# Scaled weights as 32-bit integers, adapter products in fours, and new orders for all engines

## The chip, the cores and the metric

The kernel runs on one core of a Trainium2 chip. Its time is device microseconds of one execution, of which the median of three runs is given. One further execution was recorded by the hardware profiler; all rows shown come from it, with times in microseconds from the start of its span.

## The reference

There are 16 tiles of 128 rows by 256 columns of x. For tile t an adapter number a is given. Up to layout, the reference computes:

```
y    = x W^T + s[a] (x A[a]^T) B[a]^T                      # 256 columns, adapter rank 16, 8 adapters
q(v) = clip(round(v * 127/max|v|), -128, 127) * max|v|/127 # by row
wq(w)= clip(round(w / mean|w|), -1, 1) * mean|w|           # over the whole matrix
gate = q(y) wq(w_gate)^T ; up = q(y) wq(w_up)^T            # 1024 columns
act  = up * relu(gate)^2
z    = act * rsqrt(mean(act^2) + 1e-6) * norm_w            # by row
out  = x + q(z) wq(w_down)^T
```

## The kernel before, in words

All of it is written out by hand: each of the five engines has one list of instructions, in program order, with waits on semaphores between them. Nothing is planned while it runs, so the order of the work around the change is the order of those lists.

**The head** prepares weights. Two early tiles (0 and 1) get y directly from x, W and their adapter. For the other tiles, eight effective matrices `w_eff` (W plus one adapter's product) are made: TensorE computes a product of 32 rows (`lora`, L1028, two adapters' rows masked to one by `own_rows`, L613), which sits in one of four row groups of the array, into a bank of PSUM, and VectorE adds W to it (`add_weights`, L616). The banks are borrowed from gate, up and z; `lora_ps` says which. In the old order the products are issued as three, two, one, one and one, between the projections of the early tiles.

The three FFN matrices, each in two halves of 128x1024 floats (`ffn_raw`), take four passes: the absolute sum (`sum_abs`, L357 and L619), after which TensorE adds over the partitions (`total`) and VectorE forms mean and inverse (`mean`, L623); then the product with the inverse plus a large constant whose addition rounds (`scale_weights`, L236 and L628); then the constant's removal into bf16 (`round_weights`, L240, L361 and L632); then the clip to -1..1 (`clip`, L244 and L635). These 24 passes are spread over ScalarE, VectorE and GpSimd. Gate and up halves are needed before tile 0's `gate` and `up`, the down halves only before its `down`.

**The stream** takes each tile through the same steps, several tiles in flight:

- TensorE `project(t)` writes y to PSUM; VectorE takes the row's largest value, its step and the inverse (`largest_y`, `step_y`, `inverse_step_y`); ScalarE rounds (`round_y`, L375) to a form whose lower half is the integer in half precision; TensorE turns it (`turn_q1`); ScalarE copies it to bf16 (`keep_q1`, L364).
- TensorE `gate(t)` and `up(t)`, four matmuls each, into banks of which there is one set; ScalarE takes relu and its square (`relu_gate`, L379, `square_relu`, L368); VectorE multiplies by up (`product`, L647); ScalarE sums the squares (`sum_squares`, L382).
- GpSimd multiplies by norm_w (`times_norm`, L248) and takes the root (`norm_root`, L253); VectorE takes the largest value, step and inverse (`largest_z`, `step_z`, `inverse_step_z`); GpSimd rounds (`round_z`, L256; tiles 12 and 14 on ScalarE); TensorE turns (`turn_q2`); ScalarE or VectorE copies to bf16 (`keep_q2`, L372 and L672); TensorE `down(t)`; VectorE scales and adds x (`finish`, L676); SP stores.
- The last tile goes in halves of 512 columns (the functions ending in `_half`).

SP issues all loads at the start (early x and adapters, W, gate, up, then down, norm_w, the rest of x) and one store per tile, which waits for its `finish`. TensorE starts with 14 transposes of an identity (`stay_warm`, L1019) while the first loads are under way.

Of the kernel before, what the change touches and what calls it, by code (L numbers as in the profile page):

```python
# [18 lines left out]
I32 = mybir.dt.int32  # L19
ACT = mybir.ActivationFunctionType  # L20
# [15 lines left out]
def adapter_ffn(nc, x, x_rest, adapter_of, first_in, second_in, gate_wt, up_wt, down_wt, norm_w, out):  # L36
# [15 lines left out]
    with ExitStack() as ctx:  # L52
# [15 lines left out]
        def part_of(parts, t):  # L68
# [56 lines left out]
            for n in ("y_max", "y_step", "y_inv", "inv3", "sum_sq", "norm", "norm_inv", "z_max", "z_step", "z_scale",  # L125
# [14 lines left out]
        lora_ps = [gate_ps[:, 0:HALF], gate_ps[:, HALF:I], up_ps[:, 0:HALF], up_ps[:, HALF:I],  # L140
                   z_bank[:], up_ps[:, 0:HALF], up_ps[:, HALF:I], z_bank[:]]
# [77 lines left out]
        def _(pool):  # L219
# [16 lines left out]
            def scale_weights(n, h):  # L236
                nc.gpsimd.tensor_scalar(ffn_raw[n][h][:], ffn_raw[n][h][:], w_inv[:, n:n + 1], MAGIC, ALU.mult,
                                        ALU.add).then_inc(s_mul[n][h], 1)

            def round_weights(n, h):  # L240
                nc.gpsimd.tensor_scalar(ffn_near[n][h][:], ffn_raw[n][h][:], -MAGIC, 1.0, ALU.add,
                                        ALU.mult).then_inc(s_rnd[n][h], 1)
# [10 lines left out]
            def norm_root(t):  # L253
                nc.gpsimd.tensor_tensor(at(norm, t)[:], at(sum_sq, t)[:], half[:], ALU.pow).then_inc(s_norm, 1)  # L254
# [9 lines left out]

            pool.wait_ge(s_winv, 1)
            scale_weights(0, 1)
            scale_weights(0, 0)
            pool.wait_ge(s_winv, 2)
            scale_weights(1, 0)
            scale_weights(1, 1)  # L270
            pool.wait_ge(s_rnd[2][0], 1)
            clip(2, 0)
            scale_weights(2, 1)
# [3 lines left out]
            pool.wait_ge(s_sq, 1)  # L277
            norm_root(0)
            pool.wait_ge(s_prod, 2)
            times_norm(1)  # L280
            round_z(0)
            round_weights(2, 1)
            pool.wait_ge(s_sq, 2)
            norm_root(1)
# [3 lines left out]
            norm_root(2)  # L288
            times_norm(3)
            round_z(2)  # L290
            pool.wait_ge(s_sq, 4)
            norm_root(3)
            times_norm(4)
            round_z(3)
            pool.wait_ge(s_sq, 5)
            norm_root(4)
            times_norm(5)
            pool.wait_ge(s_sq, 6)
            norm_root(5)
            round_z(4)  # L300
            times_norm(6)
            round_z(5)
            pool.wait_ge(s_sq, 7)
# [3 lines left out]
            pool.wait_ge(s_sq, 8)  # L307
# [4 lines left out]
            pool.wait_ge(s_sq, 9)  # L312
            norm_root(8)
            times_norm(9)
            pool.wait_ge(s_zturn, 7)
            round_z(8)
            pool.wait_ge(s_sq, 10)
# [3 lines left out]
            pool.wait_ge(s_sq, 11)  # L321
            norm_root(10)
            times_norm(11)
            pool.wait_ge(s_zturn, 9)
            round_z(10)
            pool.wait_ge(s_sq, 12)
            norm_root(11)
            times_norm(12)
            pool.wait_ge(s_zturn, 10)
            round_z(11)  # L330
            norm_root(12)
            times_norm(13)
            pool.wait_ge(s_sq, 14)
# [3 lines left out]
            pool.wait_ge(s_sq, 15)  # L337
            norm_root(14)
            round_z(13)
            pool.wait_ge(s_zq, 14)  # L340
# [7 lines left out]
        def _(act):  # L348
# [12 lines left out]
            def round_weights(n, h):  # L361
                nc.scalar.activation(ffn_near[n][h][:], ffn_raw[n][h][:], ACT.Identity, bias=-MAGIC).then_inc(s_rnd[n][h], 1)

            def keep_q1(t):  # L364
                nc.scalar.activation(at(q1_t, t)[:].rearrange("p k t -> p (k t)"), q_ps, ACT.Identity,  # L365
                                     bias=-HALF_BIAS).then_inc(s_q1, 1)
# [5 lines left out]
            def keep_q2(t):  # L372
                nc.scalar.activation(at(q2_t, t)[:], z_ps, ACT.Identity, bias=-HALF_BIAS).then_inc(s_q2, 1)  # L373
# [5 lines left out]
            def relu_gate(t):  # L379
                nc.scalar.activation(at(relu, t)[:], gate_ps[:], ACT.Relu).then_inc(s_relu, 1)  # L380
# [26 lines left out]
            def keep_q2_half(h):  # L407
                nc.scalar.activation(at(q2_t, LAST)[:, cols(h)], last_turned[h], ACT.Identity,
                                     bias=-HALF_BIAS).then_inc(s_last["q2keep"][h], 1)

# [4 lines left out]
            act.wait_ge(s_xa, 1)  # L415
            keep_xa(0)
            act.wait_ge(s_xa, 2)
# [10 lines left out]
            act.wait_ge(s_mul[0][1], 1)  # L428
            round_weights(0, 1)
            round_y(1)  # L430
            act.wait_ge(s_qturn, 1)
            keep_q1(0)
            act.wait_ge(s_ffn[2][0], 16)
            sum_abs(2, 0)
            act.wait_ge(s_qturn, 2)
            keep_q1(1)
            act.wait_ge(s_gate, 1)
            relu_gate(0)
            act.wait_ge(s_mul[1][0], 1)
# [12 lines left out]
            sum_squares(0)
            act.wait_ge(s_qturn, 4)
# [927 lines left out]
```

## Time and profile before

| | |
|---|---|
| median of 3 runs | 96.51 us (95.97 to 98.05) |
| the profiled execution | 96.52 us, span 94.8 us |
| TensorE matmul busy | 82.8 us (87%), 550 instructions |
| VectorE busy | 80.6 us (85%), 234 |
| ScalarE busy | 80.7 us (85%), 131 |
| GpSimd busy | 69.6 us (73%), 65 |
| mean granted TensorE clock | 0.982 |

Busy shares are means over stages of different kind. An engine's gap costs time only where the chain of waits runs through it. The names of engines in the rows are PE (TensorE matmuls), PEld (its weight loads), DVE (VectorE), ACT (ScalarE) and POOL (GpSimd); L and a number is a line of the kernel. Durations of neighbouring instructions on one engine overlap a little in the record, so from one start to the next is often 0.1 us less than a duration.

### The profile page before, as it was taken

Reading aid. Unit: us, or ns where it says so; the run is one execution under the profiler, and the core shown is the slowest. Engines: PE = TensorE matmul, PEld = TensorE weight load, DVE = VectorE, ACT = ScalarE, POOL = GpSimd, SP = SyncE. Lnnn points to the kernel's source line nnn. Section 1 sums busy time; section 2 is a strip of 40 time slices with the busy share of each in tenths; the row PEclk is TensorE's granted clock in tenths of the full one; section 3 lists DMA queues with packets and bytes.
Section 4 is the critical chain, followed back from the end, with each engine's and each line's share of the span. In section 5 each row is a group of like instructions: output and inputs, shape, how many; then the busy total and the mean of one; then the engine's idle time right before and its main releaser. Section 6 shows DMA issues by size and latency. Waiting matters only on the chain.

```text
span 94.8 us, 1746 instructions
## 1 busy us (share of the span) xinstructions
PE 82.8 (87%) x550; PEld 54.9 (58%) x550; DVE 80.6 (85%) x234; ACT 80.7 (85%) x131; POOL 69.6 (73%) x65
## 2 busy tenths in 40 slices
PE   3999994997888989999998999999998979975770
PEld 3996762663453566766856554666674655644430
DVE  1018879669997999999999999999899999999950
ACT  4119797679899999999999999999999999999520
POOL 3100090805799999899999999999899999999100
PEclk9999999589999999999999999999999999999999
DMA  2999988999500000020110010101021012110311
GB/s 42 373 396 415 415 346 312 386 393 356 168 3 7 0 0 0 0 62 15 41 52 3 0 55 7 43 12 59 0 76 38 0 55 62 55 55 5 106 55 55
DMA packets 6138, 10.72 MB, mean 113 GB/s; under 512 B 498, under 2 KB 4594, under 8 KB 6002
## 3 DMA queue, kind: packets, MB, share of 16 engines
q1 hardware_dynamic: 6128, 10.62, 30.8%
q8 instruction: 4, 0.07, 0.3%
q14 instruction: 4, 0.03, 0.1%
q10 hardware_dynamic: 2, 0.00, 0.0%
HBM read 8.52 MB, written 2.10 MB: 112 GB/s over the span
## 4 chain that ended last, share of the span: by engine, by line
ACT 65%; PE 22%; DVE 8%; issue 1%; POOL 1%; POOLq 0%; DVEq 0%
ACT squares L383 17%; ACT square L370 13%; ACT relu L380 13%; ACT q_t L373 9%; ACT y_q L377 5%; ACT q_t L365 4%; PE z_ps L1021 3%; PE up_ps L1032 3%; ACT z_q L388 2%; PE y_ps L1038 2%; PE o_ps L1094 2%; PE y_ps L1049 2%; PE gate_ps L1061 2%; DVE prod L650 1%; ACT square L395 1%
## 5 line engine op out<-in xcount | busy, mean ns | idle before, releaser
L251 POOL TENSOR_TENSOR prod_g<-prod,g_all 128x1024 f32<-128x1024 f32 x15 | 35.5, 2369 | 1.0 <-DVE prod L650 0.5
L650 DVE TENSOR_TENSOR prod<-square,up_ps 128x1024 f32<-128x1024 f32 x15 | 18.2, 1215 | 0.6 <-PE up_ps L1070 0.4
L654 DVE TENSOR_REDUCE z_max<-prod_g 128x1 f32<-128x1024 f32 x15 | 18.1, 1209 | 0.0
L1049 PE MATMUL y_ps<-w_eff,x_t 128*128 x56 | 16.1, 411 | 1.2 <-ACT y_q L377 1.1
L383 ACT ACTIVATE squares<-prod 128x1026 bf16<-128x1026 f32 x15 | 16.9, 1126 | 0.2 <-DVE prod L610 0.2
L1094 PE MATMUL o_ps<-down_t,q_t 128*128 128x256 bf16 x120 | 15.6, 273 | 1.6 <-DVE o_sb L683 1.0
L380 ACT ACTIVATE relu<-gate_ps 128x1024 f32<-128x1024 f32 x15 | 16.1, 1076 | 0.9 <-PE gate_ps L1061 0.9
L1061 PE MATMUL gate_ps<-gate_t,q_t 128*128 128x512 bf16 x60 | 16.0, 391 | 0.9 <-ACT q_t L365 0.7
L370 ACT ACTIVATE square<-relu 128x1024 f32<-128x1024 f32 x15 | 16.7, 1116 | 0.0
L1070 PE MATMUL up_ps<-up_t,q_t 128*128 128x512 bf16 x60 | 15.4, 379 | 0.6 <-DVE up_t L637 0.6
L258 POOL TENSOR_SCALAR z_q<-prod_g,z_scale 128x1024 f32<-128x1024 f32 x13 | 14.8, 1135 | 0.7 <-DVE z_scale L663 0.6
L1094 PEld LDWEIGHTS o_ps<-down_t,q_t 128*128 128x128 bf16 x120 | 11.1, 98 | 5.2 <-DVE o_sb L683 1.9
L1049 PEld LDWEIGHTS y_ps<-w_eff,x_t 128*128 128x128 f32 x56 | 10.4, 199 | 4.9 <-issue 3.4
L373 ACT ACTIVATE q_t<-z_ps 128x1024 bf16<-128x1024 f16 x10 | 10.9, 1092 | 0.1
L1101 PE MATMUL z_ps<-ident_h,z_q 128*128 128x128 f16 x120 | 9.2, 219 | 1.7 <-ACT z_q L388 1.0
L377 ACT ACTIVATE y_q<-y_ps,y_inv 128x256 f32<-128x256 f32 x16 | 8.3, 520 | 2.0 <-DVE y_inv L603 2.0
L1101 PEld LDWEIGHTS z_ps<-ident_h,z_q 128*128 128x128 f16 x120 | 7.5, 98 | 4.3 <-ACT z_q L388 1.2
L1061 PEld LDWEIGHTS gate_ps<-gate_t,q_t 128*128 128x128 bf16 x60 | 5.6, 101 | 6.4 <-ACT q_t L365 1.2
L254 POOL TENSOR_TENSOR norm<-sum_sq,half 128x1 f32<-128x1 f32 x16 | 8.8, 549 | 0.2 <-DVE sum_sq L691 0.2
L1070 PEld LDWEIGHTS up_ps<-up_t,q_t 128*128 128x128 bf16 x60 | 5.5, 98 | 5.9 <-DVE up_t L637 1.0
L683 DVE SCALAR_TENSOR_TENSOR o_sb<-o_ps,o_scale,x_res 128x256 f32<-128x256 f32 x16 | 7.6, 474 | 1.3 <-PE o_ps L1115 1.1
L594 DVE TENSOR_REDUCE y_max<-y_ps 128x1 f32<-128x256 f32 x16 | 6.6, 415 | 1.8 <-PE y_ps L1049 1.7
(101 smaller groups left out, 133.4 us busy)
## 6 DMA issues: line engine op xcount, KB each, us to landing
out<-o_sb SPq DMA_DIRECT2D x16, 128.0 KB, 1.7
x_res<-in_x SPq DMA_DIRECT2D x2, 768.0 KB, 16.2
gate_raw<-in_gate_wt SPq DMA_DIRECT2D x2, 512.0 KB, 5.7
up_raw<-in_up_wt SPq DMA_DIRECT2D x2, 512.0 KB, 7.4
down_raw<-in_down_wt SPq DMA_DIRECT2D x2, 512.0 KB, 9.1
x_t<-in_x_rest SPq DMA_DIRECT2D x1, 1024.0 KB, 15.0
second<-in_second SPq DMA_DIRECT2D x1, 512.0 KB, 4.1
g_all<-in_norm_w SPq DMA_DIRECT2D x1, 512.0 KB, 10.7
```

The costliest lines, as they stand in the source:

```text
L251: nc.gpsimd.tensor_tensor(at(prod_g, t)[:], at(prod, t)[:, 0:I], g_all[:], ALU.mult).then_inc(s_pg, 1)
L370: nc.scalar.activation(at(square, t)[:], at(relu, t)[:], ACT.Square).then_inc(s_square, 1)
L373: nc.scalar.activation(at(q2_t, t)[:], z_ps, ACT.Identity, bias=-HALF_BIAS).then_inc(s_q2, 1)
L380: nc.scalar.activation(at(relu, t)[:], gate_ps[:], ACT.Relu).then_inc(s_relu, 1)
L383: nc.scalar.activation(at(squares, t)[:], at(prod, t)[:], ACT.Square, scale=SHRINK, accum_out=at(sum_sq, t)[:]).then_inc(s_sq, 1)
L650: nc.vector.tensor_tensor(at(prod, t)[:, 0:I], at(square, t)[:], up_ps[:], ALU.mult).then_inc(s_prod, 1)
L654: nc.vector.tensor_reduce(at(z_max, t)[:], at(prod_g, t)[:], AX.X, ALU.max, apply_absolute_value=True).then_inc(s_zmax, 1)
L1049: last = nc.tensor.matmul(y_ps, x_t[:, t - EARLY, k, :], w, start=(k == 0), stop=(k == KD - 1))
L1061: last = nc.tensor.matmul(gate_ps[:, cols(h)], at(q1_t, t)[:, k, :], gate_t[k][:, cols(h)], start=(k == 0), stop=(k == KD - 1))
L1070: last = nc.tensor.matmul(up_ps[:, cols(h)], at(q1_t, t)[:, k, :], up_t[k][:, cols(h)], start=(k == 0), stop=(k == KD - 1))
L1094: last = nc.tensor.matmul(o_ps, at(q2_t, t)[:, b * P:(b + 1) * P], down_t[b // (KI // 2)][:, b % (KI // 2), :], start=(b == 0), stop=(b == ...
L1101: last = nc.tensor.transpose(z_ps[:, b * P:(b + 1) * P], as_half[:, b * P:(b + 1) * P, 0], ident_h[:])
```

## The change

**Weights.** The product with the inverse is written to the same memory as 32-bit integers, which rounds it; the clip reads those integers and writes bf16. `round_weights` and the large constant go: 18 passes in place of 24. All six clips are now GpSimd's; the six scales are ScalarE's (gate 0, up 0, down 1) and VectorE's (gate 1, up 1, down 0). The absolute sums of the down halves change places between ScalarE and VectorE.

**Adapter products.** `lora` runs as two groups of four, the first after one wait for the first masked rows, the second after the first two sums. Their banks in PSUM are assigned anew.

**Orders.** All lists of ScalarE, VectorE, GpSimd and TensorE are written in a new order. `keep_q1` for tiles 1, 4, 8, 9, 12 and 13, `round_y` for tile 3 and the second half of the last `keep_q2` move from ScalarE to VectorE; `keep_q2(0)` goes to VectorE and `keep_q2(2)` to ScalarE. Waits move with them. SP's list is unchanged.

**Idle transposes.** TensorE gets 11 ahead of `gate(0)` and 3 ahead of `project(6)`, besides the 14 at the start.

```diff
-        lora_ps = [gate_ps[:, 0:HALF], gate_ps[:, HALF:I], up_ps[:, 0:HALF], up_ps[:, HALF:I],
-                   z_bank[:], up_ps[:, 0:HALF], up_ps[:, HALF:I], z_bank[:]]
+        lora_ps = [up_ps[:, 0:HALF], up_ps[:, HALF:I], gate_ps[:, 0:HALF], gate_ps[:, HALF:I],
+                   q_bank[:], z_bank[:], up_ps[:, 0:HALF], up_ps[:, HALF:I]]
...
             def clip(n, h):
                 dst = (gate_t[h][:], up_t[h][:], down_t[h][:].rearrange("p b o -> p (b o)"))[n]
-                nc.gpsimd.tensor_scalar(dst, ffn_near[n][h][:], 1.0, -1.0, ALU.min, ALU.max).then_inc(s_clip[n][h], 1)
+                nc.gpsimd.tensor_scalar(dst, ffn_raw[n][h][:].bitcast(I32), 1.0, -1.0, ALU.min, ALU.max).then_inc(s_clip[n][h], 1)
...
+            pool.wait_ge(s_mul[0][1], 1)
+            clip(0, 1)
+            pool.wait_ge(s_mul[0][0], 1)
+            clip(0, 0)
+            pool.wait_ge(s_mul[1][0], 1)
+            clip(1, 0)
+            pool.wait_ge(s_mul[1][1], 1)
+            clip(1, 1)
+            pool.wait_ge(s_mul[2][0], 1)
             clip(2, 0)
...
+            def scale_weights(n, h):
+                nc.scalar.activation(ffn_raw[n][h][:].bitcast(I32), ffn_raw[n][h][:], ACT.Identity,
+                                     scale=w_inv[:, n:n + 1]).then_inc(s_mul[n][h], 1)
...
             def scale_weights(n, h):
-                nc.vector.tensor_scalar(ffn_raw[n][h][:], ffn_raw[n][h][:], w_inv[:, n:n + 1], MAGIC, ALU.mult,
-                                        ALU.add).then_inc(s_mul[n][h], 1)
...
+                nc.vector.tensor_scalar(ffn_raw[n][h][:].bitcast(I32), ffn_raw[n][h][:], w_inv[:, n:n + 1], None,
+                                        ALU.mult).then_inc(s_mul[n][h], 1)
...
+            def keep_q1(t):
+                nc.vector.tensor_scalar(at(q1_t, t)[:].rearrange("p k t -> p (k t)"), q_ps, HALF_BIAS, None,
+                                        ALU.subtract).then_inc(s_q1, 1)
+
+            def round_y(t):
+                dve.wait_ge(s_yinv, t + 1)
+                nc.vector.tensor_scalar(at(y_q, t)[:], y_ps, at(y_inv, t)[:], MAGIC_H, ALU.mult, ALU.add).then_inc(s_yq, 1)
...
+            def lora_first():
+                for n in range(4):
+                    lora(n)
+
+            def lora_second():
+                for n in range(4, 8):
+                    lora(n)
...
-            lora(0)
-            lora(1)
-            lora(2)
+            lora_first()
             pe.wait_ge(s_xak, 1)
             pe.wait_ge(s_second, 16)
             project_early(0)
...
+            pe.wait_ge(s_weff, 2)
+            lora_second()
             pe.wait_ge(s_abs[0][1], 1)
             pe.wait_ge(s_ones, 1)
             total(0)
             pe.wait_ge(s_yq, 1)
             project_early(1)
...
+            pe.wait_ge(s_identh, 1)
+            turn_q1(0)
             pe.wait_ge(s_abs[1][1], 1)
             total(1)
...
+            pe.wait_ge(s_weff, 4)
+            stay_warm(gate_ps, 11)
             pe.wait_ge(s_q1, 1)
-            turn_q1(1)
             pe.wait_ge(s_clip[0][0], 1)
             gate(0)
             adapter_of_tile[2] = load_adapter(2)
+            pe.wait_ge(s_yq, 2)
+            turn_q1(1)
             pe.wait_ge(s_weff, 8)
             project(2)
             pe.wait_ge(s_abs[2][0], 1)
             pe.wait_ge(s_abs[2][1], 1)
             total(2)
             pe.wait_ge(s_relu, 1)
+            pe.wait_ge(s_q1, 2)
             gate(1)
+            pe.wait_ge(s_clip[1][1], 1)
+            up(0)
             adapter_of_tile[3] = load_adapter(3)
             pe.wait_ge(s_yq, 3)
+            turn_q1(2)
             project(3)
-            pe.wait_ge(s_clip[1][1], 1)
-            up(0)
+            pe.wait_ge(s_q1, 3)
+            gate(2)
+            up(1)
...
```

VectorE's new list up to tile 1's product is, in short: the two `own_rows`, sums 0 and 1, y(0)'s maximum, step and inverse, sums 2 and 3, the gate mean, sum 4, `scale_weights(0, 1)`, y(1)'s maximum, sum 5, the up mean, y(1)'s step, sum 6, y(1)'s inverse, sum 7, `sum_abs(2, 0)`, `scale_weights(1, 1)`, `keep_q1(1)`, y(2)'s maximum, constants, step and inverse, the down mean, `floor_column(0)`, `scale_weights(2, 0)`, `product(0)`, y(3)'s maximum, step and inverse, `round_y(3)`, `floor_column(1)`, `product(1)`. ScalarE's list after the four first absolute sums is `scale_weights(0, 0)`, `keep_q1(0)`, `scale_weights(1, 0)`, `round_y(1)`, `sum_abs(2, 1)`, `relu_gate(0)`, `square_relu(0)`, `round_y(2)`, `relu_gate(1)`, `keep_q1(2)`, `square_relu(1)`, `sum_squares(0)`.

## Rows read from the trace of the kernel before

**Rows 1.** Windows by stage: length; busy PE, PEld, DVE, ACT, POOL; granted clock; DMA

```profile
26.31:79.06 52.75, 50.11 (x350) 32.32 (x349) 51.62 (x150) 52.75 (x86) 52.00 (x40) 1.00 0.07 25
...
25.17:88.10 62.93, 58.48 (x419) 37.62 (x418) 61.77 (x179) 62.55 (x102) 61.53 (x47) 1.00 0.09 29
...
23.87:88.55 64.68, 59.47 (x423) 38.32 (x422) 63.52 (x182) 63.95 (x104) 62.35 (x48) 1.00 0.10 33
```

**Rows 2.** Chain of waits in order of time: start us, us, what

```profile
6.45 0.42 PE gate_ps L1032 x2
...
7.53 1.06 PE y_ps L1038 x4
...
8.59 0.43 PE y_ps L1039 x2
...
23.87 1.22 DVE prod L650
...
31.48 0.27 ACT q_t L365
```

**Rows 3.** Timeline of the head and first tiles: start us, us, engine, line, instruction

```profile
9.61 0.41 DVE L594 TENSOR_REDUCE y_max<-y_ps 128x1 f32<-128x256 f32 x1
...
12.80 0.19 ACT L358 ACTIVATION_READ_ACCUMULATOR up_near<-up_raw 128x1 f32 x1
...
13.81 0.61 PE L1054 MATMUL o_ps<-abs_sum,ones 128*128 128x1 f32 x4
...
16.17 1.63 PE L1061 MATMUL gate_ps<-gate_t,q_t 128*128 128x512 bf16 x4 [0.19 <-DVE gate_t L637]
...
17.59 1.91 PE L1049 MATMUL y_ps<-w_eff,x_t 128*128 x4
...
21.00 1.13 PE L1049 MATMUL y_ps<-w_eff,x_t 128*128 x4
...
23.60 0.28 PE L1089 MATMUL q_ps<-ident_h,y_q 128*128 128x128 f16 x2
...
28.38 1.03 PE L1061 MATMUL gate_ps<-gate_t,q_t 128*128 128x512 bf16 x4
...
29.24 1.03 PE L1070 MATMUL up_ps<-up_t,q_t 128*128 128x512 bf16 x4
```

**Rows 4.** Windows around TensorE's clock, with the columns of rows 1

```profile
2.00:3.00 1.00, 1.00 (x7) 1.00 (x6) 0.00 (x0) 0.82 (x2) 0.00 (x0) 1.00 0.88 255
...
14.00:15.00 1.00, 0.55 (x6) 0.37 (x5) 0.97 (x4) 0.23 (x2) 0.12 (x1) 1.00 0.52 209
...
16.50:17.00 0.50, 0.50 (x3) 0.15 (x1) 0.50 (x2) 0.44 (x3) 0.50 (x1) 0.50 1.00 301
```

**Rows 5.** Instructions on the raw up weights: their DMAs' last line

```profile
DMA to landing us min/median/max: 7.0/7.4/7.8
```

**Rows 6.** Groups by line and form: count, busy us, mean ns, idle before

```profile
L1021 PE MATMUL z_ps<-ident 128*128 128x128 f32 x14 | 3.2, 425 | 1.6 <-POOL ident L222 1.6
...
L251 POOL TENSOR_TENSOR prod_g<-prod,g_all 128x1024 f32<-128x1024 f32 x15 | 35.5, 2369 | 1.0 <-DVE prod L650 0.5 <-ACT z_q L388 0.4
...
L674 DVE TENSOR_SCALAR q_t<-z_ps 128x1024 bf16<-128x1024 f16 x5 | 3.4, 680 | 0.0
...
L362 ACT ACTIVATE up_near<-up_raw 128x1024 bf16<-128x1024 f32 x2 | 2.1, 1048 | 0.0
...
L246 POOL TENSOR_SCALAR down_t<-down_near 128x1024 bf16<-128x1024 bf16 x1 | 1.1, 1145 | 3.7 <-DVE down_near L633 3.7
...
L629 DVE TENSOR_SCALAR down_raw<-down_raw,w_inv 128x1024 f32<-128x1024 f32 x1 | 0.8, 753 | 0.0
...
L241 POOL TENSOR_SCALAR down_near<-down_raw 128x1024 bf16<-128x1024 f32 x1 | 1.0, 1042 | 0.0
...
L408 ACT ACTIVATE q_t<-up_ps 128x512 bf16<-128x512 f16 x1 | 0.6, 598 | 0.8 <-PE up_ps L1108 0.8
...
L705 DVE TENSOR_SCALAR q_t<-z_ps 128x512 bf16<-128x512 f16 x1 | 0.4, 415 | 0.0
```

More of the change, by code:

```diff
@@ L557, in _ @@
             sum_squares(13)
-            act.wait_ge(s_qturn, 16)
-            keep_q1(15)
             round_z(12)
@@ L754, in _ @@
             mean(2)
+            floor_column(0)
             dve.wait_ge(s_winv, 3)
             scale_weights(2, 0)
-            dve.wait_ge(s_rnd[1][0], 1)
-            clip(1, 0)
-            dve.wait_ge(s_mul[2][0], 1)
-            round_weights(2, 0)
-            dve.wait_ge(s_rnd[1][1], 1)
-            clip(1, 1)
+            dve.wait_ge(s_up, 1)
+            product(0)
             largest_y(3)
             step_y(3)
+            inverse_cube(1)
             inverse_step_y(3)
-            constants()
@@ L767, in _ @@
-            product(0)
-            down_constant()
-            inverse_cube(1)
-            dve.wait_ge(s_floorc, 1)
-            floor_column(0)
+            round_y(3)
+            inverse_cube(2)
+            floor_column(1)
+            dve.wait_ge(s_up, 2)
+            product(1)
             largest_y(4)
-            inverse_cube(2)
+            dve.wait_ge(s_sq, 1)
+            dve.wait_ge(s_inv3, 3)
+            floor_column(2)
             step_y(4)
-            floor_column(1)
             inverse_step_y(4)
@@ L777, in _ @@
             inverse_cube(3)
-            product(1)
             largest_z(0)
+            dve.wait_ge(s_yinv, 5)
+            inverse_cube(4)
             dve.wait_ge(s_norm, 1)
+            step_z(0)
+            dve.wait_ge(s_zstep, 1)
+            inverse_step_z(0)
+            largest_y(5)
             inverse_norm(0)
-            largest_y(5)
-            dve.wait_ge(s_zmax, 1)
-            step_z(0)
-            floor_column(2)
-            dve.wait_ge(s_zstep, 1)
-            scale_out(0)
@@ L817, in _ @@
-            inverse_cube(7)
+            keep_q2(0)
+            largest_y(7)
+            step_y(7)
+            largest_z(2)
+            inverse_step_y(7)
+            dve.wait_ge(s_up, 5)
+            product(4)
+            inverse_norm(1)
+            dve.wait_ge(s_norm, 3)
+            step_z(2)
+            dve.wait_ge(s_ninv, 2)
+            scale_out(1)
+            inverse_cube(5)
             dve.wait_ge(s_zstep, 3)
             inverse_step_z(2)
-            scale_out(1)
+            largest_y(8)
@@ L905, in _ @@
-            dve.wait_ge(s_sq, 10)
-            floor_column(11)
-            inverse_step_y(13)
+            largest_y(13)
+            floor_column(10)
+            dve.wait_ge(s_qturn, 13)
+            keep_q1(12)
+            step_y(13)
+            inverse_cube(11)
+            inverse_step_y(13)
+            scale_out(8)
+            dve.wait_ge(s_o, 6)
+            finish(5)
             largest_z(9)
+            dve.wait_ge(s_up, 12)
             product(11)
-            inverse_norm(8)
@@ L921, in _ @@
             inverse_cube(13)
+            dve.wait_ge(s_qturn, 14)
+            keep_q1(13)
             largest_z(10)
-            finish(7)
-            product(12)
-            dve.wait_ge(s_zmax, 11)
+            keep_q2(8)
+            dve.wait_ge(s_norm, 11)
             step_z(10)
-            inverse_cube(14)
             floor_column(12)
@@ L1222, in _ @@
             turn_q1(8)
+            turn_q2(2)
+            up(7)
+            pe.wait_ge(s_relu, 8)
+            pe.wait_ge(s_q1, 9)
+            gate(8)
+            adapter_of_tile[11] = load_adapter(11)
+            turn_q1(9)
+            pe.wait_ge(s_yq, 11)
+            project(11)
             pe.wait_ge(s_zq, 4)
@@ L1248, in _ @@
             project(12)
[L1249 removed]
+            pe.wait_ge(s_fin, 4)
+            down(4)
+            up(9)
+            pe.wait_ge(s_relu, 10)
             gate(10)
+            pe.wait_ge(s_zq, 7)
+            pe.wait_ge(s_q2, 6)
+            turn_q2(6)
+            adapter_of_tile[13] = load_adapter(13)
             turn_q1(11)
[L1252 to L1253 removed]
+            pe.wait_ge(s_yq, 13)
+            project(13)
+            up(10)
             pe.wait_ge(s_q1, 12)
             gate(11)
[L1256 to L1259 removed]
             turn_q1(12)
[L1261 removed]
             down(5)
[L1263 to L1267 removed]
             pe.wait_ge(s_zq, 8)
```

561 lines of the change are left out of this document (236 added, 325 removed).

## The prediction

> **What bounds the kernel now.** I read the windows by stage first, to see which engine is full where; then the chain of waits, for what each stage is late for; then the timeline of the first 24 us.
>
> From tile 1's product to the start of tile 14's, ScalarE is busy 52.75 of 52.75 us, GpSimd 52.00 and VectorE 51.62 [rows 1]. Three engines are full at once, so taking work from one alone gives little: the next stands 1 us behind. Two things can shorten the run: an earlier first product, from which the full stretch hangs, and less work on whichever engine is the last to finish that stretch.
>
> The head ends at 23.87, where tile 0's product starts behind up(0) [rows 2]. up(0) waits for the clip of the second up half, which hangs on TensorE, ScalarE and GpSimd handing the weights on. In the head TensorE falls to half clock: gate(0) takes 1.63 us where a gate takes 1.03 later [rows 3, 4].
>
> **Head, step by step.** The first four adapter products run on four row groups of 32. Three took from 6.45 to 7.53 in the old order, side by side [rows 2], so I take four at the same 1.08; if the fourth ran behind them it would cost a third more, 0.36. The first two sums of w_eff no longer wait in turn, so VectorE takes tile 0's maximum when project_early ends at 9.02 (7.53 + 1.06 + 0.43) instead of behind a third sum at 9.61 [rows 3]: 0.56 with the semaphore. ScalarE rounds y(0) that much earlier, and the absolute sums of the up halves follow it. The loads don't take this back: the second up half, issued near 3.1, lands at most 7.8 later [rows 5], 10.9, before its turn at 11.3. The last sum ended at 12.99 [rows 3]; now 12.43. total(1) adds 0.55 (0.61 less the overlap [rows 3]): 13.0. There the 11 idle transposes begin. 14 took 3.25 us, 0.232 each [rows 6]: 2.55, so gate(0) starts at 15.55, against 16.17 [rows 3].
>
> The weights are ready by then. On VectorE the gate mean follows the fourth sum (10.95 + 0.35), a fifth sum 0.6 and the scale of half 1 0.67 lead to 12.5; on ScalarE the scale of half 0 ends at 13.45 (12.43 and a pass of 1.05 [rows 6]). GpSimd clips half 1 from 12.55 and half 0 to 14.75, at 1.10 a pass. The clip's price is not in the trace: no pass there reads 32-bit integers. GpSimd's one-input passes of this size lie at 1.04 (float to bf16) and 1.15 (bf16 to bf16), its two-input product at 2.37 [rows 6]. I take 1.10, since the clip has one input; below 1.04 nothing is gained, because the transposes hold gate(0) to 15.55 and the product holds GpSimd. VectorE's scale to integers: 0.75 as the float pass [rows 6], at most 1.22, its pace in the product [rows 2], which would put 0.4 ahead of product(0); a cheaper one only waits longer. ScalarE's: 1.05, at most the same 1.22 for want of a nearer row, under the 0.8 us that the transposes leave it; cheaper, it gains nothing.
>
> From gate(0) on TensorE is dense: gate 0.86 (28.38 to 29.24), turn 0.25, project 0.95 and 0.25 ahead of it for its register (start to start, all from [rows 3]), total 0.55, gate(1) 0.87, up(0) 1.03. Sum 4.76, up(0) ends at 20.31. clip(1,1) is through at 18.25, and VectorE, which has tile 2's maximum, constants, a mean and scale(2,0) to do after project(2) (17.9 + 2.2 = 20.1), is just in time. Product(0) starts at 20.35, **3.5 us earlier**. What is late next: product(1) waits for TensorE's turn, project, gate and up (0.25 + 1.20 + 0.86 + 1.03 after up(0), less the overlap of two), 23.45, against VectorE free at 22.95: a gap of 0.5.
>
> **The full stretch, engine by engine.** *GpSimd* runs from 25.17 to 88.10 [rows 1]; it starts 3.5 earlier and has clip(2,1) in place of a round at 1.04 [rows 6]: +0.1 at 1.10. End: -3.4. *ScalarE*, which has no gap at all, moves with the product as well; it loses the q1 copies of tiles 4, 8, 9, 12 and 13 at 0.27 net [rows 2], 1.35, and gets scale(2,1), 0.95 net of overlap: -0.4. End: -3.9. *VectorE*, from 23.87 to 88.55 (63.52 busy, 1.16 idle [rows 1]), gets those five copies. None of its rows has 256 half-precision columns from PSUM; 1024 took 680 ns and 512 took 415 [rows 6], so by the slope 0.28, 0.20 net of the 0.08 by which its instructions overlap: 1.0. ScalarE's 0.27 net for that shape is the upper end (+0.35); at nothing at all, the lower end, 1.0 comes back. It also gets round_y(3) at 0.33 net (as y's maximum, 0.41 [rows 3]), tile 3's maximum, step and inverse, which stood ahead of product(0), 0.6; and loses clip(2,1), 0.45, and floor_column(0), 0.12. Net +1.4. End: -3.5 + 1.4 + 0.5 (the gap) = **-1.6**. VectorE comes last; the other two have room to wait for it.
>
> New waits: keep_q1 on VectorE waits for TensorE's turn, with the next maximum and product queued behind, which ScalarE and GpSimd wait for; turns come 0.3 us or more ahead of it by the sums above. round_z(4) and (5) on GpSimd wait for turns that its own earlier z allowed. The three transposes ahead of project(6) cost 0.7 of TensorE, which waits there for round_y(5) anyway; without that cover, 0.7. Nothing is moved past SP's queue: its DMAs keep their order, the stores wait for the finishes as before.
>
> **Tail.** The last q2 half goes from ScalarE (598 ns) to VectorE (415) [rows 6], behind the last turn with nothing beside it: -0.15.
>
> **Sum.** -1.6 - 0.15 = -1.75. The profiled execution took 96.52 (span 94.8, 1.7 around it), the median is 96.51: the same. Forecast **94.8 us**, own range 93.9 to 95.7 (start and gaps by half a microsecond each way, the copies by 0.35 up and 1.0 down, hardly both at once).
>
> **The clock, rule against row.** Granted full in 2 to 3 us, with nothing on TensorE but idle transposes, and halved at 16.5 after a half-idle stretch from 14 [rows 4]. So I take it that 11 transposes ahead of gate(0) hold the clock; that they don't is the first rival. The Trainium skill, "TensorE: Matmul & The Clock Gate", part 4 on transposes, says that transpose mode does not count as a busy TensorE; by that the clock would fall here just as before, and the sum would come to 96.2.
>
> **Rivals.**
> - *The clock falls anyway*, some time after the last ordinary matmul near 13. For: it fell in the old order after turns and tiny totals [rows 4]; against: the start of the trace. Price by the slow rows against the full ones [rows 3]: gate(0) 1.63 - 1.03, project(2) 1.91 - 1.13, together 1.4 later: 96.2. Chance 0.13.
> - *VectorE closes its gaps* and GpSimd bounds. For: ScalarE, which it waited for, has 2 us of room. -3.5 + 1.4 - 1.16 = -3.26, with the tail 93.1. Against: part of the 1.16 is the chain of its own small steps. Chance 0.22.
> - *The integer clip is dear on GpSimd*, slower than before. Its five clips stand in one queue ahead of the first norm product: at c each this starts no earlier than 12.55 + 5c, and clip(2,1) adds c - 1.04. The end shifts by 12.55 + 5c - 25.17 + c - 1.04 = 6c - 13.66: a loss from c = 2.28. At 2.37, the two-input pass, +0.56 less the tail, 96.9; over 2% from 2.6. For: no integer row exists; against: type made 0.1 of difference so far [rows 6]. Chance 0.08.
> - *The four products run in turn*: the change doesn't do what it says. 0.36 in the head, 95.1; inside the forecast's own range.
>
> **Numbers.** Forecast 0.50, clock 0.13, gaps 0.22, clip 0.08, 0.07 for a stall in the new orders that I have not seen. About 2%, 1.9 us, is what a measurement can tell from no change: below 94.6 or above 98.4. Faster: the gaps 0.22 and the lower third of the forecast 0.18, 0.40. Slower by over 2%: half of the clip (c from 2.6) and 0.05 of the rest, 0.09. Same, what is left, 0.51. The range takes in forecast, gaps and clock, 0.85 less some of their edges: 93.0 to 96.4.
>
> **What would show it.** Product(0) near 20.35, gate(0) near 15.55, both at full clock (gate 1.03); GpSimd's clips at 1.1; VectorE's q1 copies at 0.28; VectorE nearly without idle time from there on while ScalarE shows gaps of some 2 us in all; tile 14's product some 1.5 us earlier. Wrong would be: half clock after 14, a clip over 1.3, or ScalarE still full.

## The result and the profile after

The changed kernel takes 92.28 us (median of four, 92.00 to 92.92) against 96.50 (four, 95.97 to 98.05): ratio 0.9584, 95% interval 0.9520 to 0.9648, 4.2 us less. The forecast was 94.8 with a range from 93.0; the time lies below it. The profiled execution is the slowest of the four: 92.92, of which 90.2 are the span and 2.7 lie around it (before: 96.52, 94.8 and 1.7). In spans the change is worth 4.6 us; the steps below are measured in the profiled execution.

The chain of waits of the changed kernel, up to the first product (start, us, what):

```profile
2.16 6.87 DMA gate_raw<-in_gate_wt
9.05 1.15 ACT gate_near L346 x2
10.20 0.36 ACT y_q L368
10.56 2.17 ACT up_near L346 x4
12.73 1.05 ACT gate_raw L350
13.86 1.05 POOL gate_t L238
14.91 0.35 issue
15.26 0.81 PE gate_ps L1032 x3
16.20 1.08 PE y_ps L1020 x4
17.28 0.34 PE o_ps L1025 x4
17.62 0.88 PE gate_ps L1032 x4
18.50 0.88 PE up_ps L1041 x4
19.41 1.22 DVE prod L594
```

Product(0) starts at 19.41 instead of 23.87 [rows 2], 4.46 earlier, and the way to it reads plainly: the second gate load, ScalarE's absolute sums, its scale, GpSimd's clip, and then TensorE without a break. Nothing in it waits for an idle transpose. Most of the 0.35 us before gate(0) is not a wait: the row has three of its four matmuls (x3), and in run f2 below, which has all four, gate(0) starts 0.15 behind the clip. So gate(0) started near 15.05. The idle transposes are two rows of the timeline (start, us, engine, line, instruction), the 14 at the start and the 11 ahead of gate(0):

```profile
1.57 3.25 PE L984 MATMUL z_ps<-ident 128*128 128x128 f32 x14 [1.57 <-POOL ident L222]
...
13.25 1.40 PE L984 MATMUL gate_ps<-ident 128*128 128x128 f32 x11
```

3.25 us for 14 is 0.232 each; 1.40 for 11 is 0.127. Behind the first product the stretch up to the first half of tile 15's product, and the rest up to the last finish, by windows (columns as in rows 1), the changed kernel; the last row is the window that answers to the third of rows 1:

```profile
19.41:78.06 58.65, 56.30 (x391) 36.87 (x397) 58.32 (x176) 58.58 (x92) 57.22 (x43) 1.00 0.17 58
78.06:87.56 9.50, 6.66 (x59) 4.15 (x57) 8.55 (x26) 6.01 (x10) 5.11 (x6) 1.00 0.16 55
...
19.41:83.91 64.50, 59.95 (x424) 39.21 (x429) 64.17 (x190) 63.87 (x100) 62.33 (x48) 1.00 0.17 57
```

and the kernel before between the same two events:

```profile
23.87:82.84 58.97, 56.03 (x391) 36.00 (x390) 57.84 (x169) 58.73 (x96) 57.35 (x43) 1.00 0.10 32
82.84:92.15 9.31, 6.47 (x58) 4.13 (x56) 7.95 (x24) 6.54 (x11) 5.01 (x6) 1.00 0.17 56
```

The stretch is 0.32 shorter, the end 0.19 longer: of 4.59 us at the last finish (92.15 to 87.56) the head gave 4.46. VectorE's five more copies are in the stretch and cost nothing: its busy time rose by 0.48 and its idle time fell from 1.13 to 0.33. The groups by line and form (count, busy us, mean ns, idle before) give the prices:

```profile
L238 POOL TENSOR_SCALAR gate_t<-gate_raw 128x1024 bf16<-128x1024 int32 x2 | 2.1, 1039 | 8.4 <-DVE gate_raw L573 8.2 <-ACT gate_raw L350 0.2
...
L585 DVE TENSOR_SCALAR q_t<-q_ps 128x256 bf16<-128x256 f16 x6 | 1.7, 281 | 0.0
...
L350 ACT ACTIVATE up_raw<-up_raw,w_inv 128x1024 int32<-128x1024 f32 x1 | 1.1, 1139 | 0.0
...
L573 DVE TENSOR_SCALAR down_raw<-down_raw,w_inv 128x1024 int32<-128x1024 f32 x1 | 0.8, 754 | 0.0
```

### The profile page after: what moved, and what is told of

The parts are those of the page before. It is cut to its first block, busy times and chain, and to the rows that moved or that the text cites. A ratio compares the mean times of both kernels' runs of the same rounds, so it can differ in the third digit from the quotient of the medians.

```text
span 90.2 us, 1763 instructions
## 1 busy us (share of the span) xinstructions
PE 79.0 (88%) x556; PEld 53.6 (59%) x564; DVE 80.0 (89%) x237; ACT 78.3 (87%) x123; POOL 67.8 (75%) x64
## 4 chain that ended last, share of the span: by engine, by line
POOL 34%; DVE 21%; PE 19%; DMA 8%; issue 8%; ACT 6%; SPq 1%; DVEq 0%; POOLq 0%
POOL prod_g L243 19%; POOL z_q L252 11%; DMA gate_raw<-in_gate_wt 8%; PE y_ps L1020 5%; DVE prod L594 5%; DVE z_max L598 4%; PE gate_ps L1032 4%; PE up_ps L1041 4%; PE o_ps L1065 3%; POOL norm L248 2%; ACT up_near L346 2%; DVE o_sb L626 2%; DVE y_max L538 2%; PE z_ps L1072 2%; DVE prod L630 1%
## 5 line engine op out<-in xcount | busy, mean ns | idle before, releaser
L1020 PE MATMUL y_ps<-w_eff,x_t 128*128 x56 | 15.4, 397 | 0.5 <-ACT y_q L368 0.5
L1041 PE MATMUL up_ps<-up_t,q_t 128*128 128x512 bf16 x57 | 14.8, 379 | 0.5 <-DVE prod L594 0.2
L1032 PE MATMUL gate_ps<-gate_t,q_t 128*128 128x512 bf16 x55 | 14.3, 379 | 0.8 <-POOL gate_t L238 0.6
L1020 PEld LDWEIGHTS y_ps<-w_eff,x_t 128*128 128x128 f32 x56 | 9.6, 189 | 2.7 <-issue 1.7
L238 POOL TENSOR_SCALAR gate_t<-gate_raw 128x1024 bf16<-128x1024 int32 x2 | 2.1, 1039 | 8.4 <-DVE gate_raw L573 8.2
L368 ACT ACTIVATE y_q<-y_ps,y_inv 128x256 f32<-128x256 f32 x15 | 7.5, 497 | 0.1
```

Source lines behind the costliest of these rows:

```text
L1020: last = nc.tensor.matmul(y_ps, x_t[:, t - EARLY, k, :], w, start=(k == 0), stop=(k == KD - 1))
L1032: last = nc.tensor.matmul(gate_ps[:, cols(h)], at(q1_t, t)[:, k, :], gate_t[k][:, cols(h)], start=(k == 0), stop=(k == KD - 1))
L1041: last = nc.tensor.matmul(up_ps[:, cols(h)], at(q1_t, t)[:, k, :], up_t[k][:, cols(h)], start=(k == 0), stop=(k == KD - 1))
```

## The experiments

The theory after the trace: nearly the whole gain is in the head and comes from the clock, the missing pass and TensorE's order; the stretch is bound by something other than VectorE. Rivals: VectorE does bound it, or GpSimd does.

### The clock

*e2, the idle transposes alone in the kernel before.*

```diff
             turn_q1(0)
+            stay_warm(gate_ps, 11)
             pe.wait_ge(s_q1, 1)
```

> The kernel before with nothing but 11 idle transposes put between tile 0's and tile 1's turn, where TensorE stands idle from 14.55 to 15.68. If they hold the clock: gate(0) at 1.03, project(2) at 1.13, product(0) 1.0 to 1.4 earlier than 23.87, time 95.1 to 95.5. If the clock falls all the same: 96.5. If the clock holds, but the clips on VectorE (1.0 ahead of up(0)) are what up(0) waits for: a gain under 0.5, 96.0 to 96.5.

Measured 95.81, between the ranges given for a clock that holds and one that falls; ratio 0.9955 (0.9911 to 0.9999). The mean granted clock was 0.992 or more in all ten executions, against 0.982 or less in all eighteen of the kernel before beside them. In the traced one project(2) takes 1.13 instead of 1.91 [rows 3]. Its first product:

```profile
22.30 1.22 DVE L650 TENSOR_TENSOR prod<-square,up_ps 128x1024 f32<-128x1024 f32 x1
```

1.57 earlier than before, a little over the upper end, and the span is 93.2 against 94.8. Of that 1.6 the medians show 0.75: between executions the span went from 92.9 to 94.2, and what lies around it from 1.7 to 3.0. The first rival's price of 1.4 for the clock was near: 1.57 here, 1.65 in f2 below.

*e1 and f2, the changed kernel without them* (the one line `stay_warm(gate_ps, 11)` left out; f2 is the same kernel run again).

> The changed kernel without the 11 idle transposes ahead of gate(0). If they hold TensorE's clock: granted clock 0.5 from about 15 on, gate(0) near 1.6 us instead of 1.03, project(2) near 1.9, product(0) up to 1.4 us later than 19.41, and the time 93.2 to 93.7. By the rule that transpose mode doesn't count as work, leaving them out changes neither clock nor time: 92.3. Third case: the clock falls, but VectorE is full there and hides the slow matmuls: clock 0.5 and 92.3 to 92.7.

> The changed kernel without the 11 idle transposes once more, for how often the clock falls: in the first look two executions of four had a mean granted clock of 0.98 and took 93.2, two had 1.00 and took 92.1. If the transposes hold the clock that else falls in some executions: again both kinds, 1.1 apart, median 92.1 to 93.2. If those two were chance: all near 92.2 with the clock at 0.99 or above.

e1: 92.64, ratio 0.9653 (0.9562 to 0.9743); f2: 93.45, ratio 0.9681 (0.9616 to 0.9746). In seven of the ten executions the mean clock was 0.963 to 0.981 and the span 91.4 to 93.1; in three it was 0.993 or 1.000 and the span 90.3 to 90.7. The traced one of f2 is of the first kind; windows of 1 us (columns as in rows 1), and its timeline:

```profile
15.00:16.00 1.00, 0.99 (x6) 0.39 (x6) 1.00 (x2) 1.00 (x3) 0.88 (x1) 1.00 0.93 327
16.00:17.00 1.00, 1.00 (x6) 0.77 (x6) 1.00 (x2) 1.00 (x3) 0.16 (x1) 0.80 0.99 327
17.00:18.00 1.00, 1.00 (x5) 0.81 (x4) 0.48 (x3) 0.97 (x2) 0.80 (x1) 0.50 1.13 390
```

```profile
15.01 1.02 PE L1032 MATMUL gate_ps<-gate_t,q_t 128*128 128x512 bf16 x4 [1.66 <-POOL gate_t L238]
...
18.30 1.86 PE L1032 MATMUL gate_ps<-gate_t,q_t 128*128 128x512 bf16 x4
...
21.06 1.22 DVE L594 TENSOR_TENSOR prod<-square,up_ps 128x1024 f32<-128x1024 f32 x1 [1.13 <-PE up_ps L1041]
```

The clock goes to half between 16 and 17, after TensorE stood idle for 1.66 ahead of gate(0); gate(1) takes 1.86 instead of 1.02 and the first product starts 1.65 later than with them. The traced execution of e1 is of the second kind:

```profile
15.24 0.81 PE L1032 MATMUL gate_ps<-gate_t,q_t 128*128 128x512 bf16 x3 [1.97 <-POOL gate_t L238]
```

TensorE stood idle there no less long (gate(0)'s first matmul is missing from the row), yet the clock stayed full and the first product started at 19.48. So the gap alone does not decide it. With the 11 transposes, none of 42 executions (the changed kernel and the eight variants of it below whose gate(0) follows them closely) was under 0.992. So they hold the clock, which without them falls more often than not, and each fall costs over a microsecond (spans of 91.4 to 93.1 against 89.5 to 90.2 of the changed kernel). The Trainium skill, "TensorE: Matmul & The Clock Gate", part 4 on transposes, has transposes not count as a busy TensorE; for these 11 this case does not bear that out.

### The other parts of the head

*e4, the products in fours alone in the kernel before:*

```diff
-            lora(0)
-            lora(1)
-            lora(2)
+            lora_first()
             ...
             project_early(0)
-            lora(3)
             ...
+            lora_second()
```

> The kernel before with nothing but the adapter products in two groups of four (banks, waits and the first sums of w_eff as in the changed kernel). By the prediction's step tile 0's maximum comes 0.56 earlier and ScalarE's sums with it, of which the weights' way to up(0) keeps at most that: 95.9 to 96.5. The rival, that the fours let everything behind them start sooner: product(0) over 1 us earlier, time under 95.5.

Measured 95.38, ratio 0.9917 (0.9874 to 0.9961): past the first theory's range and in the rival's. In the traced execution product(0) starts at 22.39, 1.48 earlier. Of this only about 0.3 is there when gate(0) starts (its row begins at 16.05 with three of four matmuls, against 16.17). The rest comes after it, where gate(0) and project(2) run at full clock:

```profile
16.90 1.13 PE L1053 MATMUL y_ps<-w_eff,x_t 128*128 x4
```

So in that execution most of the gain came through the clock, which happened to hold (0.997). In seven of nine executions it did not (0.963 to 0.982). Yet five of these seven have spans of 93.3 to 93.7, hardly behind the traced one's 93.3; the kernel before beside them had 93.9 to 96.4. The clock is therefore not all of it; where those executions gained is in no trace and stays open.

*e3, the integers alone in the kernel before* (scales write 32-bit integers, the six rounds go, clips read integers; engines and order stay):

```diff
-                nc.gpsimd.tensor_scalar(ffn_raw[n][h][:], ffn_raw[n][h][:], w_inv[:, n:n + 1], MAGIC, ALU.mult,
-                                        ALU.add).then_inc(s_mul[n][h], 1)
+                nc.gpsimd.tensor_scalar(ffn_raw[n][h][:].bitcast(I32), ffn_raw[n][h][:], w_inv[:, n:n + 1], None,
+                                        ALU.mult).then_inc(s_mul[n][h], 1)
```

> The kernel before with nothing but the weights scaled into 32-bit integers and clipped from there: the six rounding passes go, every other instruction stays on its engine and in its order. If the pass fewer is what shortened the head: three passes off ScalarE (1.05 each), two off VectorE (0.68) and one off GpSimd, product(0) 1.5 to 2.5 earlier, time 94.0 to 95.0. If the old order keeps its other waits (turns, the half clock, tile 2's maximum ahead of the up clips): only VectorE's round of down half 0 and one wait for ScalarE come off the path, 0.5 to 0.9, time 95.6 to 96.0.

Both expectations fell: 102.14, ratio 1.0526 (1.0441 to 1.0611). The timeline says why:

```profile
12.46 6.21 POOL L237 TENSOR_SCALAR gate_raw<-gate_raw,w_inv 128x1024 int32<-128x1024 f32 x2 [8.13 <-DVE w_inv L612]
...
19.76 6.07 POOL L237 TENSOR_SCALAR up_raw<-up_raw,w_inv 128x1024 int32<-128x1024 f32 x2 [1.09 <-DVE w_inv L612]
```

A scale from float to integer takes GpSimd 3.1 us, where the same pass to float took it 1.12. In the changed kernel GpSimd only reads integers (1.04), and the conversion is on VectorE (0.75) and ScalarE (1.14). One pass fewer is a gain only together with the move of the scale; the dear integer pass that the third rival feared exists, on the other side of the conversion.

*e11, the pass put back in the changed kernel* (floats again, a subtraction on GpSimd ahead of each clip):

```diff
             def clip(n, h):
+                nc.gpsimd.tensor_scalar(ffn_near[n][h][:], ffn_raw[n][h][:], -MAGIC, 1.0, ALU.add,
+                                        ALU.mult).then_inc(s_rnd[n][h], 1)
+                pool.wait_ge(s_rnd[n][h], 1)
```

> The changed kernel with the weights scaled to rounded floats again, on the engines that scale them now, and the sixth pass put back as a subtraction on GpSimd ahead of each clip (about 1.1 each, five of them ahead of the first norm product, one in the stretch). If the pass fewer is what shortens the head once the scaling is off GpSimd: two passes ahead of gate(0) and four ahead of up(0), 12.59 + 4 x 2.2 + 1.1 puts product(0) near 22.5, 3 us later, and with the pass in the stretch 95.3 to 96.5. If the gain came from the order of TensorE and the four products: under 1 us, 92.3 to 93.3.

97.32, past the first range's 96.5; ratio 1.0183 (1.0008 to 1.0359). Gate(0) comes at 17.36, 2.8 us behind the last idle transpose, the clock falls, and product(0) starts at 23.80, 4.39 later:

```profile
17.36 1.48 PE L1035 MATMUL gate_ps<-gate_t,q_t 128*128 128x512 bf16 x3 [2.78 <-POOL gate_t L241]
...
21.38 1.52 PE L1035 MATMUL gate_ps<-gate_t,q_t 128*128 128x512 bf16 x4
```

With the clock's price of 1.4 taken off, the pass on GpSimd is worth some 3 us by itself, by estimate. The parts do not add: here the late gate(0) cost the clock as well.

*e12, TensorE's old order of project(3) and up(0) in the changed kernel:*

```diff
-            up(0)
             adapter_of_tile[3] = load_adapter(3)
             pe.wait_ge(s_yq, 3)
-            turn_q1(2)
             project(3)
+            pe.wait_ge(s_clip[1][1], 1)
+            up(0)
+            turn_q1(2)
```

> The changed kernel with tile 3's project put back ahead of tile 0's up on TensorE, as in the kernel before. If that order is a step of the gain: up(0) 1.0 to 1.2 later, and product(0) with it, 93.0 to 93.5. If the stretch takes it up (the maximum of tile 3 is then ready behind product(0), and product(1) waits less): 92.3 to 92.8.

94.38, too scattered for a verdict by times (0.976, 0.940 to 1.012). The trace is clear:

```profile
21.46 1.22 DVE L594 TENSOR_TENSOR prod<-square,up_ps 128x1024 f32<-128x1024 f32 x1 [1.64 <-PE up_ps L1041]
```

It is 2.05 later, more than expected, since project(3) there also waits 0.45 for its rounded y; the last finish starts at 89.60, 2.04 later. Nothing of it is taken up behind.

*e10, the later loads held back:*

```diff
             load_weights(0, 1, gate_wt)
+            sp.wait_ge(s_second, 16)
             load_weights(1, 0, up_wt)
```

> The changed kernel with the loads from the first up half on issued only when the second small load has landed, so that the gate halves have the queues to themselves. If the head hangs on the gate loads (the chain of waits begins with them; the second half's absolute sum waits until 9.05): its sum starts near 8.0, the gate mean 0.5 to 0.8 earlier, product(0) 0.5 to 1.0 earlier, 91.4 to 91.8. If VectorE, which has hardly a gap from 11 us on, sets product(0): no change, 92.3. If the up halves then come late: 92.5 to 93.5.

92.80, ratio 0.9661 (0.9259 to 1.0063). The gate loads land 6.4 us after issue instead of 6.5: they were not held up by what came behind them, so the experiment did not move what it was meant to. The other traces say more. In the nine of the changed kernel and its variants with this head, product(0) follows the start of ScalarE's last absolute sum of up (11.05 to 11.79) by 7.83 to 8.08 each time. But in e1, e8 and f5 the second gate half's sum started at 7.94 to 8.05, a microsecond earlier than here, and product(0) still came at 19.31 to 19.72; there the adapter products started later (6.37 to 6.46, here 5.72). So an earlier gate load alone does not help: two ways of about the same length, over the load and over tile 0's y, meet in ScalarE's list. That is read from the traces, not tested.

### The stretch

Each of the next nine runs changes the work of one engine between the first product and tile 15's, or moves work between two. They are compared over the same window; the table has its length and the busy time of the three engines, from the traced execution, and the median time.

| kernel | stretch | VectorE | ScalarE | GpSimd | time |
|---|---|---|---|---|---|
| changed | 58.65 | 58.32 | 58.58 | 57.22 | 92.28 |
| e5, VectorE more | 61.36 | 61.17 | 59.54 | 58.48 | 95.32 |
| e6, ScalarE more | 60.64 | 58.50 | 60.57 | 57.31 | 94.35 |
| e7, GpSimd more | 59.89 | 58.71 | 59.01 | 59.09 | 93.45 |
| e9, VectorE less | 58.68 | 57.65 | 58.60 | 57.26 | 92.50 |
| f5, ScalarE less | 58.57 | 58.23 | 57.95 | 57.50 | 92.22 |
| e8, copies back | 61.39 | 57.93 | 60.09 | 57.34 | 94.84 |
| before | 58.97 | 57.84 | 58.73 | 57.35 | 96.5 |
| f3, VectorE less | 58.96 | 57.10 | 58.72 | 56.51 | 96.50 |
| f4, ScalarE less | 58.31 | 57.50 | 57.87 | 57.37 | 96.41 |
| f1, copies moved | 61.01 | 58.60 | 58.02 | 56.51 | 99.82 |

*More work* on one engine of the changed kernel (e5 has three such passes on VectorE, e6 two on ScalarE, e7 two on GpSimd):

```diff
             product(4)
+            nc.vector.tensor_scalar(junk0[:], g_all[:], w_inv[:, 0:1], None, ALU.mult)
```

> The changed kernel with 2.0 us more of work on VectorE alone: after the products of tiles 4, 8 and 12 one more pass over 1024 columns into a tile that nobody reads (0.75 each, 0.67 net). If VectorE bounds the stretch from the first product on (its idle time there is 0.33 of 64.50): 1.7 to 2.0 more, 94.0 to 94.3. If GpSimd bounds it (the chain of waits runs over GpSimd from 40 to 72 us): part of it is hidden, 92.6 to 93.5.

> The changed kernel with 2.0 us more on ScalarE alone: after the squares of tiles 4 and 9 one more pass over 1024 columns into a tile that nobody reads (about 1.0 net each). ScalarE's idle time in the stretch is 0.63. If all three engines are full: 1.2 to 2.0 more, 93.5 to 94.3. By the prediction's sum (VectorE last, ScalarE with some 2 us of room): nothing, 92.3.

> The changed kernel with 2.1 us more on GpSimd alone: after the norm products of tiles 4 and 9 one more one-input pass over 1024 columns (1.04 each) into a tile that nobody reads. GpSimd's idle time in the stretch is 2.17. If GpSimd bounds the stretch: 2.0 more, 94.3. If VectorE does, GpSimd's idle time takes it: at most 0.5 more, 92.3 to 92.8.

Ratios to the kernel before 0.9889 (0.9833 to 0.9945), 0.9771 (0.9727 to 0.9814) and 0.9697 (0.9637 to 0.9757). The stretch grew by 2.71, 1.99 and 1.24. On ScalarE all of the 2.0 arrived, so the prediction's 2 us of room were not there. On GpSimd 1.24 of 2.1 arrived: even 1.43 us of idle time cover only part, so idle time is not room. VectorE's 2.71 for a planned 2.0 have a reason in the groups, which show one pass three times:

```profile
L891 DVE TENSOR_SCALAR junk<-g_all,w_inv 128x1024 int32<-128x1024 f32 x1 | 1.5, 1482 | 0.0
L826 DVE TENSOR_SCALAR junk<-g_all,w_inv 128x1024 int32<-128x1024 f32 x1 | 1.1, 1061 | 0.0
L752 DVE TENSOR_SCALAR junk<-g_all,w_inv 128x1024 int32<-128x1024 f32 x1 | 0.7, 748 | 0.0
```

The passes also lengthened GpSimd's work (58.48 busy instead of 57.22; the last section says where), so e5 is not a test of VectorE alone.

*Less work* on one engine, copies of z's integers cut to half (the edit of e9; f3 cuts all five of VectorE's, f4 and f5 ScalarE's for tiles 5, 7 and 10):

```diff
-                nc.vector.tensor_scalar(at(q2_t, t)[:], z_ps, HALF_BIAS, None, ALU.subtract).then_inc(s_q2, 1)
+                n = I if t == 0 else HALF
+                nc.vector.tensor_scalar(at(q2_t, t)[:, 0:n], z_ps[:, 0:n], HALF_BIAS, None, ALU.subtract).then_inc(s_q2, 1)
```

> The changed kernel with VectorE's copies of z's turned integers for tiles 4, 8, 11 and 13 cut to the first 512 of 1024 columns (0.265 less each, 1.06 in all; the second half of these tiles keeps older values, which leaves part of the computation out). If VectorE alone bounds: 1.0 less, 91.3. If ScalarE, with 0.63 of idle time, is next: 0.4 to 0.7 less, 91.6 to 91.9. If GpSimd bounds: nothing, 92.3.

> The changed kernel with the same three copies of ScalarE cut to 512 columns, 1.3 less in all (part of the computation is left out). If ScalarE alone bounds its stretch (idle 0.07 us of 58.65 from the first product to the last tile's): 1.0 to 1.3 less, 91.0 to 91.3. If VectorE, with 0.33 of idle time, is next: 0.3 less, 91.9 to 92.1. If VectorE bounds: 92.3.

> The kernel before with VectorE's five copies of z's turned integers cut to the first 512 of 1024 columns (0.265 less each, 1.3 in all; the other halves keep older values, which leaves part of the computation out). If VectorE bounds the stretch: 95.2. If ScalarE does: 96.5.

> The kernel before with three of ScalarE's ten copies of z's turned integers (tiles 5, 7 and 10) cut to 512 columns, about 0.45 less each, 1.3 in all (the other halves keep older values, which leaves part of the computation out). If ScalarE bounds the stretch: 95.1 to 95.6. If VectorE does: 96.5.

Ratios 0.9597 (0.9556 to 0.9638), 0.9611 (0.9525 to 0.9697), 1.0051 (1.0003 to 1.0098) and 1.0101 (0.9996 to 1.0205). The windows of e9 and of f4:

```profile
19.13:77.81 58.68, 56.87 (x392) 36.92 (x397) 57.65 (x175) 58.60 (x92) 57.26 (x43) 1.00 0.18 61
```

```profile
23.88:82.19 58.31, 55.77 (x390) 35.99 (x390) 57.50 (x168) 57.87 (x96) 57.37 (x43) 1.00 0.10 32
```

VectorE is the bound in neither kernel. Three of e9's four cut copies lie in the stretch, 0.8 us less, and four of f3's five, 1.06 less; both give 0.0 (in e9 the idle time grows to 1.03 and the stretch stays). In the kernel before, ScalarE comes nearest: 1.3 less shortens the stretch by 0.66, though the times don't show it. In the changed kernel its 1.3 give 0.08, so the theory that ScalarE alone bounds both falls. The chain of waits moves with the work. Its shares of the span are, in this order, for the kernel before, f4, the changed kernel and e9:

```profile
ACT 65%; PE 22%; DVE 8%; issue 1%; POOL 1%; POOLq 0%; DVEq 0%
...
POOL 31%; PE 29%; DVE 16%; ACT 14%; issue 6%; DVEq 0%; POOLq 0%; ACTq 0%
...
POOL 34%; DVE 21%; PE 19%; DMA 8%; issue 8%; ACT 6%; SPq 1%; DVEq 0%; POOLq 0%
...
ACT 55%; PE 14%; DVE 14%; POOL 10%; issue 4%; POOLq 0%; DVEq 0%
```

In the changed kernel the chain runs over GpSimd from 40 to 72 us; in e9, with the same length of stretch, it runs over ScalarE. That fits two ways of nearly equal length side by side, of which the second stays when the first is shortened. No run took work off GpSimd or TensorE, so how much either bounds by itself is not shown.

*The disputed copies*, given back to ScalarE in the changed kernel (e8), and moved alone in the kernel before (f1, with the waits that the move makes needed):

```diff
 # e8
             relu_gate(3)
+            keep_q1(4)
 ...
             product(2)
-            dve.wait_ge(s_qturn, 5)
-            keep_q1(4)
```

> The changed kernel with the copies of tiles 4, 8, 9, 12 and 13's turned y back on ScalarE. VectorE loses 1.0 us net (by the prediction's sum, which has VectorE last, the time falls by that: 91.3). If all three engines are full and ScalarE is as much a bound as VectorE: it gets 1.35 net against 0.63 of idle time, so 0.7 to 1.4 more, 93.0 to 93.7. A stretch bounded by GpSimd alone: 92.3.

> The kernel before with nothing but the copies of tiles 4, 8, 9, 12 and 13's turned y moved from ScalarE to VectorE (and the waits that this makes needed). By the prediction's step VectorE comes last and gets 1.0 us net for them: 97.5. If ScalarE bounds the stretch from the first product on and VectorE's 1.16 us of idle time there are only waiting for it: 1.0 to 1.4 less, 95.1 to 95.5. If GpSimd bounds it: 96.5.

e8: 94.84, ratio 0.9859 (0.9809 to 0.9910). f1: 99.82, ratio 1.0378 (1.0245 to 1.0511). Both lie past every forecast made for them. Both directions cost: 2.74 us of stretch and 2.04 (f1 took 3.6 more than the 96.24 of the kernel before beside it; in its traced execution the head gives another 1.11). In e8 VectorE, which lost the work, is idle for 3.46 of 61.39 us. In f1 the groups of ScalarE show what comes in its place, waits for gates and for y's scale that did not exist:

```profile
L384 ACT ACTIVATE relu<-gate_ps 128x1024 f32<-128x1024 f32 x13 | 13.6, 1049 | 1.9 <-PE gate_ps L1068 1.9
...
L380 ACT ACTIVATE y_q<-y_ps,y_inv 128x256 f32<-128x256 f32 x13 | 6.5, 499 | 1.4 <-DVE y_inv L597 1.2 <-issue 0.2
```

The copy moved alone stands in a queue that was ordered without it, so gates come late. In the new order of all engines the five copies are free on VectorE, and in the same order they are dear on ScalarE. For each copy one place in the other engine's list was tried; whether another place would cost less is not shown.

## Why the prediction was wrong

The sum was -3.5 in the head, +1.9 for VectorE's stretch, -0.15 at the end. Measured: -4.46, -0.32, +0.19. The head was right in direction and 0.96 short; the stretch was wrong.

- **The failed step is VectorE's end of the stretch** ("VectorE comes last; the other two have room to wait for it"). It added 1.4 of net work and a gap of 0.5 to VectorE's window [rows 1], as though its 1.16 us of idle time had to stay. In the same window of the changed kernel (19.41 to 83.91) VectorE's busy time is 0.65 higher and its idle time 0.83 lower, and the window is 0.18 shorter instead of 1.9 longer. The prices were right (the copy 0.281 against 0.28, the scale 0.75); the base was not: f3 and e9 show that VectorE did not set the stretch in either kernel, so work added to it has no fixed price. "The other two have room to wait for it" failed too: e6 found none on ScalarE. The rival "VectorE closes its gaps" is nearest to what happened; that GpSimd then bounds, as it said, is open (e7 brought 1.24 of 2.1, and the chain runs over it, but in e9 over ScalarE).
- **The gap before product(1)** did not come: it starts 2.75 behind product(0), and VectorE is hardly idle in between.
- **The idle transposes** were priced from the 14 at the start, 0.232 each [rows 6]; the 11 took 0.127 each. They ended at 14.65 instead of 15.55 and held nothing; gate(0) waits for the clip and starts near 15.05: 0.5 of the missing 0.94 in the head.
- **From gate(0) to product(0)** some 4.36 instead of 4.80, the rest of the 0.94: the wait for project's register, 0.25, is not there, and the total takes 0.36 instead of 0.55.
- **Tile 0's maximum** came 0.53 earlier relative to the first adapter product (2.70 behind it instead of 3.23), as forecast with 0.56. But "the loads don't take this back" was wrong in this execution: the prediction looked at the up loads, and it was the second gate half's sum that started at 9.05 behind its load, 0.41 later than before, so that the last sum ends at 12.73 instead of 12.43. Of this step 0.26 is left. SP's list is the same, and the load's time goes from 5.7 to 7.1 us between the traces, so this part is chance as far as the runs show.
- **The four adapter products** ran side by side: tile 0's projection starts 1.10 behind the first of them, where three took 1.08. The rival that they run in turn fell.
- **The clock** held, as taken. The row it was taken from is no evidence, though: at 2 to 3 us the column says 1.00 [rows 4], while the transposes there run at 0.232. e1, f2 and e2 are the evidence; taking it as held was right on a poor ground.
- **The clip** at 1.04 instead of 1.10, ScalarE's integer scale at 1.14 instead of 1.05: within the bounds, without effect.
- **The tail** gained nothing: behind the last z, the two half copies on VectorE take 0.42 each in turn.

## What to carry to other kernels

Where three engines are full in a fixed order, the sum of one engine's work is no forecast: work taken from one gave 0.0 to half of itself, work added cost 0.6 to 1.4 of itself, and moving the same five copies alone lost 2.0 us one way and 2.7 the other. Look for the gain where there is one path (here the head). Take a re-ordering of everything as one step; here the stretch stayed as long as it was to 0.3 us, which one case does not make a rule. Price an instruction from rows near its place: the same transpose cost 0.232 us at the start and 0.127 later.

## What the hardware showed that was not expected

- GpSimd writes 32-bit integers from floats at 2.85 to 3.38 us for 128x1024 (e3), against 1.12 to floats; reading integers costs it 1.04 in the changed kernel. The same conversion takes VectorE 0.75 and ScalarE 1.14.
- VectorE's one-input pass from SBUF took 0.75, 1.06 and 1.48 in e5, and GpSimd's small root, mostly 0.54 there, took 0.82 and 0.98 where it overlapped the first two of them. The Trainium skill, "SBUF — State Buffer", section on the two separate sides, tells of a port pair that VectorE and GpSimd take by an exclusive lock, so that the later one waits; these rows agree with it. In the changed kernel VectorE's three integer scales fall into GpSimd's idle time and take 0.75 each.
- Without the 11 transposes the clock fell in seven of ten executions of one and the same program. A single profile would have said that they do nothing (e1), or that they are worth 1.65 us (f2).
